# Eight-core sandwich layer: four edits to bank choice, load order and the last pass

### What does this kernel compute?

```python
x = L0_attn_x                                   # (4, 2048, 2048) f32
# attention: 16 heads of 128, causal, gated
a = layernorm(x)
q, k, v = proj(a, q_w), proj(a, k_w), proj(a, v_w)
av = softmax(mask(q @ k.T / sqrt(128))) @ v
out = (av * sigmoid(q @ gate_w.T + gate_b)) @ o_w.T
x = x + layernorm(out)
# feed-forward, 5632 wide, ternary weights with scales
h = layernorm(x)
hdn = silu((h @ gate_w.T) * gate_s) * ((h @ up_w.T) * up_s)
x = x + layernorm((hdn @ down_w.T) * down_s)
```

### What does the change do?

- `h2_turn` gets its first bank as an argument: the turn of tile 0, which stands in the middle of tile 2's matmuls, goes to banks 4 and 5 instead of 0 and 1. All other turns keep theirs.
- `gen_o`: tile 1's projection over column groups 2 and 3 first does four steps in the older bank of the ring, then four in the other, then alternates as before.
- `last_pass`: the last tile's 44 matmuls of 512 columns become 2 x 44 of 256 columns in two banks, each half evicted by itself.
- First loads: role A issues both value weights when x0 has landed (before: x1, x2), the key weights at x1 (x3), the query weights at x2 (x4). Role B issues the first value weights at x2 (before: x1), the rest as before. x0 is loaded in two halves, and its statistics wait for the half that they read.

```diff
 # load_x
-        self.x_in[t] = self.q.dma("Y", self.xin[t % 4][:, :],
-                                  self.d["x"][t], w)
+        n = 2 if t == 0 else 1
+        self.x_part[t] = [self.q.dma(
+            "Y", self.xin[t % 4][:, D // n * i:D // n * (i + 1)],
+            self.d["x"][t][:, D // n * i:D // n * (i + 1)], w)
+            for i in range(n)]
+        self.x_in[t] = self.x_part[t][-1]
 # x_stats
-        ta = self.stats(st, [(x[:, 512 * j:512 * j + 512], [self.x_in[t]])
+        part = self.x_part[t]
+        ta = self.stats(st, [(x[:, 512 * j:512 * j + 512],
+                              [part[j * len(part) // 4]])
                              for j in range(4)], mv)
 # gen_o
-        for kc in self.o_done:
-            for c in (2, 3):
-                self.mm(self.bank(4 + c)[:, :], self.gat[:, kc, 128:256],
+        c0 = self.ring[self.ring_at % 2] - 4
+        c1 = 5 - c0
+        order = [(kc, c0) for kc in range(4)] + [(kc, c1) for kc in range(4)]
+        order += [(kc, c) for kc in self.o_done[4:] for c in (c0, c1)]
+        for kc, c in order:
+            self.mm(self.bank(4 + c)[:, :], self.gat[:, kc, 128:256],
 # prologue
-        for key, t in ((("v", 0, 0), 1), (("v", 0, 1), 2), (("k", 0), 3),
-                       (("q", 0), r.Q0 and 8 or 4), ("gate", r.Q0 and 9 or 5),
+        for key, t in ((("v", 0, 0), r.Q0 and 2), (("v", 0, 1), r.Q0 and 2),
+                       (("k", 0), r.Q0 and 3 or 1), (("q", 0), r.Q0 and 8 or 2),
+                       ("gate", r.Q0 and 9 or 5),
...
+        weights(0)
         self.x_stats(0)
 # out_proj
-                    self.h2_turn(0)
+                    self.h2_turn(0, 4)
...
-                self.h2_turn(t - 1)
+                self.h2_turn(t - 1, 4 * ((t - 1) % 2))
 # ffn
-                self.h2_turn(r.NQ - 1)
+                self.h2_turn(r.NQ - 1, 0)
 # last_pass
-            b = (bank0 + t) % 8
-            for i in range(ITN):
...
-                tk = self.mm(self.bank(b)[:, :], self.hdn[:, t, i, :],
-                             self.wd[m % WES][:, 512 * (i % 2):][:, 0:512],
-                             i == 0, i == ITN - 1, w, tok=(i == ITN - 1))
+            cut = 512 if t < r.NQ - 1 else 256
+            tks = []
+            for h in range(512 // cut):
+                b = (bank0 + t + h) % 8
+                for i in range(ITN):
...
+                    tk = self.mm(self.bank(b)[:, 0:cut], self.hdn[:, t, i, :],
+                                 self.wd[m % WES][:, 512 * (i % 2) + cut * h:]
+                                 [:, 0:cut],
+                                 i == 0, i == ITN - 1, w, tok=(i == ITN - 1))
+                tks.append((b, tk))
...
-            ev = q.do("V", (lambda f=f, b=b: lambda e: e.tensor_tensor(
-                f[:, :], self.bank(b)[:, :], self.k["ds2"][:, :], ALU.mult))(),
...
+            for h, (b, tk) in enumerate(tks):
+                c = slice(cut * h, cut * h + cut)
+                ev = q.do("V", (lambda f=f, b=b, c=c, cut=cut: lambda e: e.tensor_tensor(
+                    f[:, c], self.bank(b, cut), self.k["ds2"][:, c],
+                    ALU.mult))(),
...
+                for j in range(h, h + cut // 256):
```

More of the change, by code:

```diff
@@ L189, in __init__ @@
         self.x_in, self.x_mv, self.x_cast, self.x_sq = {}, {}, {}, {}
+        self.x_part = {}
         self.h1_v, self.h1_s, self.h1_tr = {}, {}, {}
@@ L744, in gen_o @@
     def gen_o(self):
-        for kc in self.o_done:
-            for c in (2, 3):
-                self.mm(self.bank(4 + c)[:, :], self.gat[:, kc, 128:256],
[L750 to L753, removed]
+        c0 = self.ring[self.ring_at % 2] - 4
[4 more added lines that the diff above has]
+            self.mm(self.bank(4 + c)[:, :], self.gat[:, kc, 128:256],
+                    self.wo_at[kc][:, 512 * c:512 * c + 512],
+                    kc == 0, False, [self.ct("wo", kc), self.gat_tok[kc]]
+                    + (self.bf[4 + c] if kc == 0 else []))
+            yield 512
     def attention(self):
@@ L965, in o_norm, with h2_turn @@
             self.load_xb(t + 2, [self.spill[t], th])
-    def h2_turn(self, t):
+    def h2_turn(self, t, sb):
         q = self.q
         h2 = self.h2b[t % 2]
-        sb = 4 * (t % 2)
         for half in range(2):
@@ L1157, in last_pass @@
         for t in range(r.NQ):
-            b = (bank0 + t) % 8
-            for i in range(ITN):
-                m = DC * WDS + i // 2
-                w = [self.ct("wd", m)] + (self.bf[b] if i == 0 else [])
-                tk = self.mm(self.bank(b)[:, :], self.hdn[:, t, i, :],
-                             self.wd[m % WES][:, 512 * (i % 2):][:, 0:512],
-                             i == 0, i == ITN - 1, w, tok=(i == ITN - 1))
+            cut = 512 if t < r.NQ - 1 else 256
[3 more added lines that the diff above has]
+                for i in range(ITN):
+                    m = DC * WDS + i // 2
+                    w = [self.ct("wd", m)] + (self.bf[b] if i == 0 else [])
+                    tk = self.mm(self.bank(b)[:, 0:cut], self.hdn[:, t, i, :],
[3 more added lines that the diff above has]
+                tks.append((b, tk))
             if t < r.NQ - 1:
@@ L1171, in last_pass @@
             f, mv, st = self.f[t % 2], self.k["mv"][t % 4], self.k["std"]
-            ev = q.do("V", (lambda f=f, b=b: lambda e: e.tensor_tensor(
-                f[:, :], self.bank(b)[:, :], self.k["ds2"][:, :], ALU.mult))(),
[L1174 to L1179, removed]
+            for h, (b, tk) in enumerate(tks):
[3 more added lines that the diff above has]
+                    ALU.mult))(),
+                    [tk, self.ds_tok[DC], self.ds_tok[DC + 1],
+                     self.f_free.get(t - 2)])
+                self.bf[b] = [ev]
+                for j in range(h, h + cut // 256):
+                    tb = q.do("V", (lambda t=t, j=j, f=f: lambda e: e.bn_stats(
+                        st[:, t, DC + j, :], f[:, 256 * j:256 * j + 256]))(),
+                        [ev])
             ta = q.do("V", (lambda t=t, mv=mv: lambda e: e.bn_aggr(
```

### What does the profiler show before the change?

How to read it: one execution, slowest core, us unless ns; L and a number is a source line. 1 busy time by engine, 2 the same in 40 slices (tenths; PEclk the granted TensorE clock), 3 DMA queues, 4 the chain that set the end, 5 groups by cost and what they waited for, 6 DMA issues and landing times.

```text
span 1715.9 us, 29179 instructions; the slowest of 8 cores (1710.0 to 1715.9 us)
## 1 busy us (share of the span) xinstructions
PE 1661.5 (97%) x11759; PEld 1108.6 (65%) x11820; DVE 552.1 (32%) x1222; ACT 369.2 (22%) x617; POOL 127.6 (7%) x245
## 2 busy tenths in 40 slices
PE   3999999999999899999999999999999999999996
PEld 3677677777765445666666666666666788888742
DVE  5555565555563565111111111111111011111254
ACT  3543434444343223111111111111111000000022
POOL 0000000000000000000000000000002111111000
PEclk9999999999999999999999999999999999999998
DMA  9634333433323336344334433443346454444476
GB/s 245 116 62 87 63 64 74 89 59 62 63 38 99 123 147 163 66 74 74 63 61 74 75 62 62 74 74 62 62 74 119 85 71 71 72 72 71 78 222 196
DMA packets 44348, 153.14 MB, mean 89 GB/s; under 512 B 5168, under 2 KB 6320, under 8 KB 39600
## 3 DMA queue, kind: packets, MB, share of 16 engines
q0 software_dynamic: 34704, 102.81, 35.5%
q1 hardware_dynamic: 9504, 48.38, 8.6%
HBM read 235.09 MB, written 18.87 MB: 148 GB/s over the span
## 4 chain that ended last, share of the span: by engine, by line
PE 93%; DMA 3%; DVE 2%; issue 1%; ACT 0%; DVEq 0%; ACTq 0%; SPq 0%; POOLq 0%
PE psum L358 92%; PE psum L363 1%; DMA xin<-x_l 1%; DMA a_wb<-wq_d 1%; DVE st L388 1%; DMA a_yb<-y_d 0%; DVE a_xb L944 0%; DVE a_Bb L550 0%; DVE a_V L513 0%; DVE a_yb L1205 0%; DVE psum L631 0%; ACT a_yb L1199 0%; ACT a_absq L533 0%; DVE a_yb L1210 0%; ACT a_h1b L418 0%
## 5 line engine op out<-in xcount | busy, mean ns | idle before, releaser
L358 PE MATMUL psum<-a_h2T,a_fw 128*128 128x384 bf16 x4128 | 671.3, 326 | 0.0
L358 PEld LDWEIGHTS psum<-a_h2T,a_fw 128*128 128x128 bf16 x4128 | 403.9, 98 | 266.8
L358 PE MATMUL psum<-a_wd,a_hdn 128*128 128x256 bf16 (+1 forms) x2764 | 344.6, 288 | 0.4
L358 PEld LDWEIGHTS psum<-a_wd,a_hdn 128*128 128x128 bf16 x2772 | 271.2, 98 | 73.5
L358 PE MATMUL psum<-a_h1T,a_wb 128*128 128x384 bf16 x1536 | 292.2, 326 | 2.5 <-DMA a_wb<-wq_d 0.6
L1035 DVE SCALAR_TENSOR_TENSOR a_hdn<-psum,cf,a_sg 128x384 bf16<-128x384 f32 x132 | 81.5, 618 | 594.4 <-PE psum L358 589.6
L1026 ACT ACTIVATE a_sg<-psum,cf 128x384 bf16<-128x384 f32 x132 | 76.5, 580 | 592.5 <-PE psum L358 592.5
L358 PEld LDWEIGHTS psum<-a_h1T,a_wb 128*128 128x128 bf16 x1536 | 145.4, 98 | 85.0 <-issue 0.9
L638 ACT ACTIVATE a_P<-psum 128x512 bf16<-128x512 f32 x192 | 109.5, 570 | 236.4 <-DVE psum L631 230.8
L358 PE MATMUL psum<-a_wb,a_h1T 128*128 128x256 bf16 x1152 | 148.9, 275 | 5.5 <-DMA a_wb<-wv_d 5.5
L631 DVE TENSOR_TENSOR psum<-psum,a_Bb 128x128 f32<-128x128 f32 (+3 forms) x225 | 108.0, 480 | 59.8 <-PE psum L358 59.7
(11 more groups left out here) (84 smaller groups left out, 852.3 us busy)
## 6 DMA issues: line engine op xcount, KB each, us to landing
a_fw<-wg_d POOLq DMA_DIRECT2D x43, 512.0 KB, 5.2
a_fw<-wu_d POOLq DMA_DIRECT2D x43, 512.0 KB, 6.0
a_wd<-wd_d POOLq DMA_DIRECT2D x66, 256.0 KB, 4.1
xin<-x_l SPq DMA_DIRECT2D x9, 1024.0 KB, 13.0
a_xb<-x_l SPq DMA_DIRECT2D x9, 1024.0 KB, 5.0
y_d<-a_xb SPq DMA_DIRECT2D x9, 1024.0 KB, 3.9
a_yb<-y_d SPq DMA_DIRECT2D x9, 1024.0 KB, 7.1
a_wb<-wv_d POOLq DMA_DIRECT2D x16, 512.0 KB, 7.9
```

Source lines behind the costliest of these rows:

```text
L358: return self.q.do("T", lambda e: e.matmul(out, lhsT, rhs, start=start, stop=stop, skip_group_check=True), waits, tok)
```

### How fast was the old version?

| what | value |
|---|---|
| median of 3 runs (lowest, highest) | 1715.67 us (1714.37, 1716.13) |
| profiled execution: its own time, its span | 1717.66 us, 1715.9 us |
| spans of role A, cores 0, 2, 4, 6 | 1714.6, 1712.6, 1713.4, 1715.9 us |
| spans of role B, cores 1, 3, 5, 7 | 1710.0, 1711.7, 1712.7, 1711.5 us |
| granted TensorE clock, all cores | 0.994 to 0.997 |
| TensorE, VectorE, ScalarE busy (core 6) | 97%, 32%, 22% |
| TensorE's longest waits on core 6 | first tile 13.0, value weights 5.5, copy out of the first turn's bank 4.5 us |
| TensorE's wait for the same copy on core 1 | 4.5 us |

### What happened to the run time?

The kernel needs nearly the same time, 0.37% less.

The changed kernel takes 1708.95 us (median; 1707.6 to 1709.65) where the kernel before takes 1715.67: ratio 0.9963, 95% interval 0.9952 to 0.9974. In some runs the cores of one die or of both show a lower granted clock over the whole span and take 1755 to 2022 us (the changed kernel once, 1998.9 us); such runs are left out of the ranges and comparisons here, while three milder ones of 1731 to 1739 us are kept and named.

A forecast was written before the change was run, and what follows sets the result against it. TensorE, busy 97% of the span, was taken to bound the kernel; savings at the turn, clock, role A's weights and x0 brought both roles to 1706.9 us, forecast 1708.3 for remaining slow stretches, range 1705 to 1712.5.

The forecast's parts named there:

- The turn's wait falls from 4.54 to about 1.0 us: At tile 0's turn, both roles: TensorE waits only for VectorE's read of tile 1's banks, about 1.0 us, taking away 3.5 us.
- About 2 us more come from the clock: Behind the first turn's wait: granted clock 0.50 for some 5.5 us costs about 2 us, which a 1 us gap should not cause.
- Early weights give role A 3 us of the 5.45: Role A's prologue: value weights issued at x0's landing arrive in time but share full DMA engines, so 3 us of 5.45 counted.
- x0 in halves, 0.5 us: At the first load: two of four statistics (2.5 us) overlap the load, giving 0.5 us, counted for both roles.
- the sum: Role A 1715.9 - 3.5 - 2 - 3 - 0.5 = 1706.9 us; role B 1712.7 - 3.5 - 1.8 - 0.5 = 1706.9.
- The projection order gives 0.2 us at most: In tile 1's output projection: the new order of steps between banks gains 0.2 us at most.
- The last pass gives nothing: Last tile's halves: matmuls grow about 1 us, hidden because VectorE takes the last bank only at 1702.11; evictions cost the same.
- a slow stretch on some core: With eight cores some will keep a slow stretch, so the forecast is 1708.3 us where both roles came to 1706.9.

### Why was the prediction right?

The forecast was 1708.3 us; 1708.95 was measured. The main cause is the bank of the first turn (the 16 transposes of tile 0 in the middle of tile 2's output projection): with that edit alone the kernel took 1708.96 us beside 1715.42, and with all the others but not that one about 1714.0.

- **"The turn's wait falls from 4.54 to about 1.0 us": right.** It was predicted from when VectorE's read of tile 1's banks ends, and the wait is 0.92 to 0.93 us on all eight cores. Before, the matmul behind the turn needed bank 0, whose copy stood in VectorE's queue behind all of tile 1's norm. Banks 4 and 5 need only the first part of that norm to be over, and the bank that comes next is free already.
- **"About 2 us more come from the clock": right in the mechanism, somewhat low in size.** Behind a stand of 4.5 us the granted clock was 0.50, which is 1.2 GHz, for some microseconds; behind one of 0.93 us it stayed at 1.00, 2.4 GHz. The forecast counted 5.5 us at half pace as 2 us lost; half pace over 5.5 us loses 2.75, and on the core that it was read from the same matmuls took 9.69 us before and 6.90 after, a loss of 2.8. The cores of role A lost 1.7 to 2.8 us, 2.3 in the mean, and those of role B 2.0 in the mean. The price was also measured by itself: with 16 useless matmuls in the wait, the projection went on no sooner, but the stretch around it was 2.3 us shorter in role A and 2.0 in role B, and the kernel took 1713.3 us, 2 less. The wait's 3.6 us and these 2.0 to 2.3 come near the 5.7 to 6.0 us by which the stretch shrank in the full change. The Trainium skill, "TensorE: Matmul & The Clock Gate", Part 1, has half rate as the state of an idle array and full rate as what activity releases; these traces agree. The Trainium skill, on the same page, section "Wait — 56ns, not 53.3ns?", gives 215.7 ns from matmul to matmul at 512 columns and full rate; in the changed kernel 11 matmuls with none waiting take 2.37 us from the first start to the start behind the last, 215 ns each, which fits it.
- **"Early weights give role A 3 us of the 5.45": too large.** TensorE's wait for value weights went from 5.4 to 5.9 us on the four cores of role A to 0 to 3.4. But the weights took DMA share from the x tiles: on core 6, x5 landed at 36.8 us and not at 33.2, and of 5.5 us of waiting saved there 5.2 came back as waits for normed tiles. Over the four cores 1.3 us were saved. With the load order alone put back, x5 landed at 32.5 us, which shows the cause. Together with x0 in halves the last tile's transposes came 2.0 us earlier in role A, where 3.5 had been forecast, and with the load order put back 0.9 of that was lost. In the time it is nothing: 1708.73 us with the old order, 1708.95 with the new.
- **"x0 in halves, 0.5 us": about so in role A, nothing in role B.** The first transposes of role A start at 12.0 to 12.6 us in the mean in the five kernels with the halves and at 12.8 to 13.1 in the three without. In role B, for which the sum counts the 0.5 too, it is 17.0 to 17.9 beside 17.2 to 18.0. It was not timed alone.
- **"The projection order gives 0.2 us at most": too small for role B.** From the last tile's transposes to the last attention transpose role B takes 707.4 us in all five kernels with the new order and 708.3 in the three without, and the wait of an output-projection matmul for the copy of the last head's queries out of its bank fell there from 1.1 to 0.3 us. In role A it is 477.5 beside 477.6. This edit was not timed alone either; 0.9 us is the most that role B's spans can owe to it, and the time shows none of it.
- **"The last pass gives nothing": right in the time.** With the last tile whole the kernel took 1708.9 us. One reason given was off, though: the 88 half matmuls do not make the pass 1 us longer. From the first to the last down-projection matmul role A takes 344.9 us with the halves and 344.6 without. The 0.119 us counted for a matmul of 256 columns equals the busy time of 16 in a row divided by 16 (1.91 us), with the end of the last one in it; from start to start it is 0.109. VectorE, busy with tile 7, takes the last tile up late either way.
- **The sum was struck on the wrong base, and that it came out within 0.7 us is partly luck.** It started from the longest span of one profile (1715.9 us) and came to 1706.9, and 1.4 us were added for a slow stretch on some core. No such stretch is left: in the changed kernel the same matmuls behind the turn run at a granted clock of 1.00. But the metric is not the longest span, it lay 1.6 to 1.9 us above it in every run (1717.66 beside 1715.9); the changed kernel's longest span is 1707.1 us in the mean. And core 6 was a late one of its role: over 13 runs of the kernel before, role A's cores had a mean span of 1712.0 us and role B's 1710.8, and the longest was 1713.6 in the mean. They are at 1706.2 and 1705.3 with the turn alone, and at 1704.6 both with the full change. So 9.0 us were taken off a start of 1715.9, where the longest span fell by 6.5 from 1713.6 in the mean; and the missing 1.7 us between span and time were made up by 1.4 us for something else. Role A did gain another 1.6 us from the other three edits, and role B 0.6. But the time follows the slowest of eight cores, whose spans differ by 2 to 6 us within a run, and the time did not move: 1708.96 us with the turn alone, 1708.95 with all four.

What stays open: why role A's tail (first down-projection matmul to the end) became shorter. In the traces it is 360.0 to 360.6 us in the mean of the cores in the three kernels that have at most the turn's edit or the useless matmuls, and 358.4 to 359.2 in the five that have the other edits, also in the one without the early weights and in the one without the halves. The landing of tile 7's residual took 8.15 us on core 6 before and 6.09 after, which is a part of it, but not shown to follow from any edit.

### What carries over to other kernels?

When a matmul waits for a copy, look at what stands ahead of that copy in the copying engine's queue. Here the copy still came 3.7 us after the turn began, and 3.6 us of waiting went away all the same, because the next matmul now needed a bank that had been free for long. Count a stand of TensorE of 4.5 us in this kernel as 6.2 to 7.3: the wait, and 1.7 to 2.8 us for the half-clock stretch behind it. Where the DMA engines are full, as in this prologue, an earlier load for one consumer is a later one for another. And in a kernel timed by its slowest core, a gain on one group of cores is no gain in the time until the others have it too.

### What did the runs show of the hardware?

Adding 16 matmuls of 512 columns (3.6 us of TensorE work) to the kernel made it 2 us faster, because the clock did not fall.

What the clock took behind a stand of the same 4.54 us varied with the core. From the first matmul behind it to the next turn the cores of role A took 9.36, 9.11, 8.59 and 9.69 us (cores 0, 2, 4, 6), and three cores of role B 8.59 to 8.60 and the fourth 9.69. In the kernel with the useless matmuls, and in the changed one, it was 6.9 us on all eight. So one core's trace of such a stretch carries about 1 us of chance. The clock fell while TensorE stood, not when it went on: on core 6 of the kernel before (columns as in the earlier trace rows)

```profile
564.00:566.00 2.00, 0.00 (x0) 0.00 (x0) 2.00 (x4) 0.00 (x0) 0.00 (x0) 1.00 1.03 434
566.00:568.00 2.00, 0.00 (x0) 0.00 (x0) 1.30 (x5) 0.62 (x2) 0.00 (x0) 0.80 0.92 389
568.00:570.00 2.00, 1.45 (x4) 0.59 (x6) 0.18 (x1) 2.00 (x2) 0.00 (x0) 0.50 0.00 0
```

The granted clock of the profile does not tell the whole pace of TensorE. In the prologue of the same core it reads 1.00, yet the work goes at about half of its later pace: 16 transposes take 1.87 us at first and 1.06 later, and 16 matmuls of 256 columns 3.57 us and 1.91 later.

```profile
24.96 1.87 PE L363 MATMUL psum<-cb,a_h1b 128*128 128x128 bf16 x16 [3.35 <-DVE st L388]
...
41.27 1.06 PE L363 MATMUL psum<-cb,a_h1b 128*128 128x128 bf16 x16
42.16 1.91 PE L358 MATMUL psum<-a_wb,a_h1T 128*128 128x256 bf16 x16
```

```profile
30.00:35.00 5.00, 2.72 (x13) 1.90 (x14) 0.00 (x0) 0.11 (x1) 0.53 (x1) 1.00 1.05 239
```

No run here shows why the column reads 1.00 there.
